# Modulation rows of an adaLN and mixture-of-experts kernel computed in four column groups of the PE array

## What was changed

Each matmul of a row job is cut into four of 128 columns, and the q-th writes its 4 useful rows to partitions 32q to 32q+3 of PSUM. `c_silu` becomes 128x32 per chunk, with 28 zero columns, cleared by VectorE before ScalarE's Silu writes the other four. A row is thus kept as 128 partitions x 128 with batch b of column block q on partition 32q+b. ScalarE's reads and the four VectorE steps that bound a gain (through `mod_tmp`) now work on 128x128 instead of 4x512. One 128x128 transpose turns a row to columns in place of four 4x128 ones, and a row is stored by four DMAs instead of one.

```diff
@@ -43,6 +43,7 @@
 S = 96
 DIV_MUL, DIV_SHIFT = 683, 16
 NOV = (K * T - 1) // S
+QUAD = 32
 NCOL = 56
 RING = 10
 TURNS = E // RING
@@ -104,7 +105,7 @@
         b2_bc = sb("b2_bc", [P, D])
         gate = sb("gate", [P, NC, E])
         c_raw = sb("c_raw", [P, NC, NB])
-        c_silu = sb("c_silu", [P, NC, NB])
+        c_silu = sb("c_silu", [P, NC, QUAD])
         mod_col = sb("mod_col", [P, 2, NC, NB])
         stats = sb("stats", [P, NT, 6])
         mv = sb("mv", [P, NT, 2])
@@ -131,9 +132,11 @@
         scatter_at = sb("scatter_at", [S, NCOL], U32)
         over_at = sb("over_at", [S, 2], U32)
 
-        mod_tmp = act[0:NB, :, :]
-        row_sa, row_ca = bc[0:NB, GB, 2, :], bc[0:NB, GB, 1, :]
-        row_of = [bc[0:NB, n, 3, :] for n in range(4)]
+
+
+        mod_tmp = act[:, :, 0:P]
+        row_sa, row_ca = bc[:, GB, 2, 0:P], bc[:, GB, 1, 0:P]
+        row_of = [bc[:, n, 3, 0:P] for n in range(4)]
 
         ring_g = [h[0:S, c, :].bitcast(F32) for h in (attn_hi, attn_lo) for c in range(NC)] + [
             norm[0:S, t, :] for t in range(PAIR)]
@@ -194,6 +197,7 @@
         mask_landed = sem("mask_landed")
         h2_written = [sem(f"h2_written{s}") for s in range(2)]
         bexp_landed = sem("bexp_landed")
+        silu_cleared = sem("silu_cleared")
         silu_done = sem("silu_done")
         hi_ready = sem("hi_ready")
         lo_ready = sem("lo_ready")
@@ -287,6 +291,11 @@
 
             return raw[:, s, :] if s < FIRST else bc[:, (SB, CB)[s - FIRST], :, :].rearrange("p b d -> p (b d)")
 
+        def store_row(queue, n):
+            for q in range(NC):
+                queue.dma_start(mod_rows[n, :, q * P:(q + 1) * P], row_of[n][q * QUAD:q * QUAD + NB, :]
+                                ).then_inc(mod_stored[n], 16)
+
         def slot3(s):
             return slot(s).rearrange("p (c n) -> p c n", c=NC)
 
@@ -333,10 +342,10 @@
                     sp.wait_ge(gains_ready, 1)
                 else:
                     sp.wait_ge(m_read, ROW[n] + 1)
-                sp.dma_start(mod_rows[n], row_of[n]).then_inc(mod_stored[n], 16)
+                store_row(sp, n)
 
             def broadcast(n):
-                sp.wait_ge(mod_stored[n], 16)
+                sp.wait_ge(mod_stored[n], NC * 16)
                 sp.dma_start(bc[:, n, :, :].rearrange("p b d -> p (b d)"),
                              mod_rows[n:n + 1].rearrange("a b d -> a (b d)").broadcast_to([P, NB * D])
                              ).then_inc(mod_landed[n], 16)
@@ -410,7 +419,8 @@
         def _(a):
             s = nc.scalar
             a.wait_ge(c_landed, 16)
-            s.activation(c_silu[:], c_raw[:], ACT.Silu).then_inc(silu_done, 1)
+            a.wait_ge(silu_cleared, 1)
+            s.activation(c_silu[:, :, 0:NB], c_raw[:], ACT.Silu).then_inc(silu_done, 1)
 
             def split_hi(u, slot, h):
                 c = slice(2 * h, 2 * h + 2)
@@ -421,14 +431,15 @@
                 s.copy(dst, src).then_inc(m_read, 1)
 
             def read_row(job, dst):
-                read_m(job, dst, ps_m[0:NB, job % 2, :])
+                read_m(job, dst, ps_m[:, job % 2, 0:P])
 
             def read_row_plus_1(job, dst):
                 a.wait_ge(m_done, job + 1)
-                s.activation(dst, ps_m[0:NB, job % 2, :], ACT.Copy, bias=1.0).then_inc(m_read, 1)
+                s.activation(dst, ps_m[:, job % 2, 0:P], ACT.Copy, bias=1.0).then_inc(m_read, 1)
 
             def read_col(job, n):
-                read_m(job, mod_col[:, n, :, :].rearrange("p c b -> p (c b)"), ps_m[:, job % 2, 0:NC * NB])
+                read_m(job, mod_col[:, n, :, :],
+                       ps_m[:, job % 2, 0:P].rearrange("p (c r) -> p c r", r=QUAD)[:, :, 0:NB])
 
             def modulate(n):
 
@@ -514,10 +525,10 @@
             a.wait_ge(x2_ready, NT)
             a.dma_start(b_exp, bexp).then_inc(bexp_landed, 16)
             a.wait_ge(gains_ready, 2)
-            a.dma_start(mod_rows[GB], row_of[GB]).then_inc(mod_stored[GB], 16)
+            store_row(a, GB)
             a.wait_ge(exp_in, 1)
             s.activation(w_tmp[:, 1, :], w_tmp[:, 0, :], ACT.Exp).then_inc(exp_done, 1)
-            a.wait_ge(mod_stored[GB], 16)
+            a.wait_ge(mod_stored[GB], NC * 16)
             a.dma_start(bc[:, GB, :, :].rearrange("p b d -> p (b d)"),
                         mod_rows[GB:GB + 1].rearrange("a b d -> a (b d)").broadcast_to([P, NB * D])
                         ).then_inc(mod_landed[GB], 16)
@@ -696,6 +707,7 @@
                                     ).then_inc(picks_ready, 1)
                     v.wait_ge(picks_ready, m + 1)
 
+            d.memset(c_silu[:], 0.0).then_inc(silu_cleared, 1)
             link(d.memset(before[:, 0, :], 0.0))
             for h in range(2):
                 for j in range(SPLIT):
@@ -1069,17 +1081,16 @@
                 if job >= 2:
                     pe.wait_ge(m_read, job - 1)
                 for c in range(NC):
-                    ins = t_.matmul(ps_m[0:NB, job % 2, :], c_silu[:, c, :], slot3(slot)[:, c, :],
-                                    start=(c == 0), stop=(c == NC - 1))
+                    for q in range(NC):
+                        ins = t_.matmul(ps_m[q * QUAD:(q + 1) * QUAD, job % 2, 0:P], c_silu[:, c, :],
+                                        slot3(slot)[:, c, q * P:(q + 1) * P],
+                                        start=(c == 0), stop=(c == NC - 1))
                 ins.then_inc(m_done, 1)
 
             def mod_columns(row, job):
 
                 pe.wait_ge(m_read, job - 1)
-                for c in range(NC):
-                    ins = t_.transpose(ps_m[:, job % 2, c * NB:(c + 1) * NB], row[:, c * P:(c + 1) * P],
-                                       ident[0:NB, 0:NB])
-                ins.then_inc(m_done, 1)
+                t_.transpose(ps_m[:, job % 2, 0:P], row, ident).then_inc(m_done, 1)
 
             def transposes(n):
                 pe.wait_ge(norm_ready, n + 1)
```

## The computation

```python
mod = (_silu(L0_c) @ L0_wmod).reshape(L0_c.shape[0], 6, 1, -1)
sa, ca, ga, sb, cb, gb = (mod[:, 0], mod[:, 1], mod[:, 2], mod[:, 3], mod[:, 4], mod[:, 5])
ga = (2 * (ga >= 0) - 1) * jnp.maximum(jnp.abs(ga), 0.25)
gb = (2 * (gb >= 0) - 1) * jnp.maximum(jnp.abs(gb), 0.25)
h = _layernorm(x, axis=-1) * (1 + ca) + sa
x = x + ga * _L0_attn_ref(h, L0_attn_w1, L0_attn_w2, L0_attn_b2, L0_attn_sparse_mask)
h = _layernorm(x, axis=-1) * (1 + cb) + sb
x = x + gb * _L0_ffn_ref(h, L0_ffn_gate_w, L0_ffn_expert_w, L0_ffn_expert_b)
return x
```

## Baseline

| | before |
|---|---|
| time, median of 3 runs | 269.69 us (269.43 to 269.79) |
| span of the profiled execution (its own time beside it is not recorded) | 268.2 us |
| PE busy | 203.4 us (76%) |
| VectorE busy | 198.6 us (74%) |
| ScalarE busy | 141.6 us (53%) |
| GpSimd busy | 141.0 us (53%) |
| mean granted TensorE clock, share of full speed | 0.844 |
| DMA | 66.96 MB, mean 250 GB/s |

### One profiled run, no edit

One profiled execution on the slowest core, in us unless ns is written; L12 is line 12 of the kernel. 1 busy time (PEld: TensorE's weight loads), 2 busy tenths in 40 slices (PEclk: granted clock), 3 DMA queues, 4 the chain that ended last, 5 costly groups with the idle time before them and its releaser, 6 DMA issues.

```text
span 268.2 us, 3229 instructions
## 1 busy us (share of the span) xinstructions
PE 203.4 (76%) x896; PEld 136.4 (51%) x896; DVE 198.6 (74%) x296; ACT 141.6 (53%) x223; POOL 141.0 (53%) x125
## 2 busy tenths in 40 slices
PE   0599999996876589441999999999999999950000
PEld 0484363644665477241667767677676776720000
DVE  0654763479999996871287989979899798924993
ACT  3402566496423012100298989889898898702420
POOL 0001010706998600346876878778787573663671
PEclk9999999998896555555599999999999999985555
DMA  6999807998153489902359999999999631029932
GB/s 163 399 392 384 323 0 286 424 356 330 60 195 98 176 288 381 396 5 66 95 156 359 334 328 377 354 368 351 383 372 339 257 123 38 20 69 328 363 149 100
DMA packets 19373, 66.96 MB, mean 250 GB/s; under 512 B 3424, under 2 KB 3552, under 8 KB 14624
## 3 DMA queue, kind: packets, MB, share of 16 engines
q1 hardware_dynamic: 15064, 57.29, 58.1%
q0 software_dynamic: 4096, 8.40, 9.4%
q10 hardware_dynamic: 200, 1.12, 1.0%
HBM read 60.47 MB, written 10.52 MB: 265 GB/s over the span
## 4 chain that ended last, share of the span: by engine, by line
PE 62%; DVE 20%; DMA 7%; issue 5%; ACT 3%; SPq 1%; POOLq 0%; DVEq 0%; ACTq 0%
PE ps_m L1063 11%; PE ps_m L1061 11%; PE ps_m L1062 11%; PE ps_m L1072 7%; PE ps_t L1214 5%; PE ps_t L1119 3%; DMA raw<-y_rows 2%; PE ps_y L1228 2%; DMA raw<-in_w2t 2%; DVE h L676 2%; DVE w_lo L607 2%; DVE raw L906 2%; DVE h L674 2%; PE ps_t L1061 2%; DVE stats L615 2%
## 5 line engine op out<-in xcount | busy, mean ns | idle before, releaser
L607 DVE TENSOR_TENSOR w_lo<-raw,w_hi 128x1024 fp32r<-128x1024 f32 x56 | 70.6, 1286 | 14.2 <-ACT w_hi L417 14.2
L417 ACT CAST w_hi<-raw 128x1024 fp32r<-128x1024 f32 x56 | 57.0, 1052 | 6.8 <-DMA raw<-in_w 3.0
L1061 PE MATMUL ps_m<-w_hi,ht_hi 128*96 128x512 f32 x128 | 52.9, 413 | 0.0
L1063 PE MATMUL ps_m<-w_hi,ht_lo 128*96 128x512 f32 x128 | 51.2, 400 | 0.0
L1062 PE MATMUL ps_m<-w_lo,ht_hi 128*96 128x512 f32 x128 | 51.1, 399 | 0.0
L854 DVE TENSOR_TENSOR ht_lo<-ps_t,ht_hi 128x384 fp32r<-128x384 f32 x32 | 17.7, 552 | 12.2 <-ACT ht_hi L556 6.7
L939 POOL TENSOR_SCALAR rstd<-mv 128x1 f32<-128x1 f32 (+1 forms) x10 | 5.1, 508 | 41.0 <-DVE mv L616 41.0
L1063 PEld LDWEIGHTS ps_m<-w_hi,ht_lo 128*96 128x96 f32 x128 | 21.1, 165 | 9.1 <-issue 0.6
L1062 PEld LDWEIGHTS ps_m<-w_lo,ht_hi 128*96 128x96 f32 x128 | 21.2, 166 | 6.8 <-issue 0.5
L1061 PEld LDWEIGHTS ps_m<-w_hi,ht_hi 128*96 128x96 f32 x128 | 21.2, 165 | 7.0
L1072 PE MATMUL ps_m<-raw,c_silu 128*4 128x512 f32 x48 | 21.4, 592 | 0.1
(11 more groups left out here) (143 smaller groups left out, 410.5 us busy)
## 6 DMA issues: line engine op xcount, KB each, us to landing
raw<-in_wexp SPq DMA_DIRECT2D x26, 1024.0 KB, 10.1
raw<-in_wmod SPq DMA_DIRECT2D x6, 1024.0 KB, 13.8
bc<-in_wexp SPq DMA_DIRECT2D x6, 1024.0 KB, 10.3
raw<-y_rows SPq DMA_DIRECT2D x8, 512.0 KB, 7.8
bc<-mod_rows SPq DMA_DIRECT2D x3, 1024.0 KB, 7.2
xs<-in_x SPq DMA_DIRECT2D x2, 1024.0 KB, 12.8
h_rows<-h SPq DMA_DIRECT2D x8, 256.0 KB, 2.1
out<-xs SPq DMA_DIRECT2D x8, 256.0 KB, 2.5
```

What stands on the lines that cost most here:

```text
L417: s.copy(w_hi[:, u % 2, c, :], slot3(slot)[:, c, :]).then_inc(hi_ready, 1)
L607: d.tensor_tensor(w_lo[:, j % 2, c, :], slot3(slot)[:, c, :], w_hi[:, j % 2, c, :].bitcast(F32), ALU.subtract).then_inc(lo_ready, 1)
L1061: t_.matmul(out_, l_hi(c), r_hi(c), start=(c == 0), stop=False)
L1063: ins = t_.matmul(out_, l_lo(c), r_hi(c), start=False, stop=(c == NC - 1))
```

## Measured

The edit saved 1.7% of the run time.

The changed kernel takes 265.06 us (264.51 to 265.80, 4 runs) against 269.74 us (269.43 to 269.85) of the kernel before: 4.68 us less, ratio 0.9825 with a 95% interval of 0.9806 to 0.9844. It is faster.

The account below looks back on a forecast made before the run. From 23 to 68 us no single engine limits: TensorE's row jobs, then a DMA stream to the last broadcast. Gain 3.8 us earlier, less 1.0 for store issues, about 3; sum put at about 3.3: 266.4 us, range 263.3 to 270.3.

Parts of the forecast that it names:

- No single engine is the limit from 23 to 68 us: From 23 to 68 us: TensorE's row jobs, then a DMA stream from first store to last broadcast; no single engine limits.
- Four column groups stream together: TensorE row jobs: columns cost about 0.9 us, so issue limits, about 2.6 us for 32 records.
- A row job saves 1.0 us: TensorE: each row job, 3.6 us before, gets 1.0 us shorter; two save 2.0 us up to the attention products.
- The rival, that the groups do not overlap and the kernel gets slower: TensorE: row jobs take 4.4 instead of 3.6 us, with extra store issues; kernel near 270.4 us; slower given 0.15.
- The gain is ready 3.8 us earlier: First gain row, ahead of its store: jobs 2.0, column transposes 0.4, ScalarE read 0.3, gain steps 1.1 us.
- The gain steps: VectorE's four steps on 4x512, 0.41 and 0.68 us each, 2.2 in all, should halve: 1.1 us.
- The jobs' term: TensorE, up to the attention products: two shorter row jobs save 2.0 us.
- The column transposes: TensorE, up to the attention products: 8 become 2, saving 0.4 us.
- Three more store issues cost 1.0 us: DMA issues at the first gain row's store: three more of 0.34 us each, 1.0 us against the gain.
- The last broadcast sets VectorE's second norm and so the end: Broadcast issued at 59.32 lands just ahead of VectorE's first scaled rows (67.80); about 3 us earlier, later stages only shift.
- TensorE's later jobs only have to keep up: TensorE's row jobs after the first two give at least about 3 us, so VectorE is not held elsewhere.

## Looking back

### Why the prediction was right on the time and wrong on the size and place of its main terms

**The main cause.** The kernel became 4.7 us faster (269.74 to 265.06 us, ratio 0.9825, 0.9806 to 0.9844) mostly because a modulation row now takes TensorE 1.08 us instead of 3.6. TensorE set the pace of this stretch in the kernel before: it was busy for 38.89 of the 39 us from 23 to 62, and five row jobs stood on its path. The first two rows, 2.21 instead of 7.03 us, feed the column factors, the attention tiles and the first gain, whose broadcast GpSimd and, through the two-deep `act` buffer, VectorE and ScalarE wait for. With each row job done three times in the new layout (2.8 us a job, 7.27 for the first two with an idle 1.54 us in them) the kernel took 268.78 us, ratio 0.9942 (0.9913 to 0.9971), so about 3.2 of the 4.7 us went back, give or take 0.9. With the jobs left short and ScalarE's first reads, the column transposes and the first gain's steps doubled, it took 266.27 us, ratio 0.9851 (0.9818 to 0.9884): about 0.7 us, give or take 1.0. The remaining 0.8 us is within these intervals; in part it can be that the tripled later jobs were still 0.8 us shorter each than the old ones.

**No single engine is the limit from 23 to 68 us: wrong up to 52 us.** The prediction split the stretch into a TensorE part ahead of the first store and a DMA stream behind it, and gave TensorE's later jobs no term. In the kernel before, the chain of work that ended last ran through TensorE alone up to 52.54 us, then through ScalarE's normalization and GELU to the split of the first expert weights at 55.22.

**Four column groups stream together: right. A row job saves 1.0 us: wrong, it saved 2.5.** The prediction took 0.08 us for each of 32 records, from 4x4 transposes that come at 0.65 us for 8, as a limit of issue, above the 0.9 us that it gave the columns themselves. The records came at 34 ns, four within 109 ns in the middle of a job, against 429 ns for one record of 512 columns: the columns were the limit and not the issue. So the tiny transposes were no bound for a stream of matmuls in alternating column groups. The Trainium skill, "TensorE: Matmul & The Clock Gate", section on packing small matmuls, says that matmuls in different column groups run together and gives 2.38 times for three groups at 512 columns; this trace agrees, with 3.3 times for four groups (3.6 to 1.08 us). The same section says that a load of weights overlaps running matmuls only when the row group differs; here all 32 loads of a job have the same rows and differ in the column group alone, each takes 105 to 111 ns, and they fit beside 32 matmuls in 1.08 us. They overlap all the same, and the measurement decides.

**The rival, that the groups do not overlap and the kernel gets slower: real in part, the price far too high.** With the four matmuls of each group in a row, instead of taking turns, a job took 2.43 us, not the 4.4 of that rival, and the kernel 266.13 us, ratio 0.9878. Even this order is 1.2 us shorter than the old job, and the starts of its records show two streams side by side for most of it: 24 records come 58 ns apart on average, where one at a time they come 109 ns apart. The price of 4.4 us rested on 128-column transposes at 136 ns a record; one at a time these matmuls need 109.

**The gain is ready 3.8 us earlier: nearly right, for partly wrong reasons.** The first store began 4.2 us earlier (39.99 to 35.81), 4.7 counted from the start of the first row job. The gain steps gave 1.15 us where 1.1 was forecast, 0.41 and 0.68 becoming 0.22 and 0.29. Of the 4.8 us that two jobs save, about 1.4 were lost to new waits: TensorE now stands idle 0.96 us for VectorE's first normalized rows and 0.40 for the next, and ScalarE reads the column factors only 3.4 us earlier, counted from the first job. The jobs' term was less than half of what was measured, and those waits were not in the sum. The column transposes gave 0.27 us where 0.4 was forecast.

**Three more store issues cost 1.0 us: right.** The four take 1.31 us in place of 0.34; the weight load behind them went out 3.2 us earlier where the store itself was 4.2 earlier.

**The last broadcast sets VectorE's second norm and so the end: wrong.** In the kernel before, VectorE's first scaled rows at 67.80 us followed its own statistics without a wait. The broadcast's issue moved 2.7 us, the time 4.7. With both second-norm broadcasts issued ahead of two 1 MB reloads, VectorE's 1.74 us of idle time went away, yet the kernel took 265.46 us, ratio 0.9831, no less than with the change alone. VectorE's two scaling steps then took 1.12 and 1.66 us beside GpSimd's addition instead of 0.76 and 0.75 behind it. The Trainium skill, "SBUF — State Buffer", summary of rules, warns that a VectorE operation with two SBUF inputs and a GpSimd operation that reads SBUF do not run together: the second to issue waits until the first is done. Each scaling step reads two SBUF tensors, and the trace agrees: the step of 1.66 us ends 0.55 us behind the end of GpSimd's addition, as does the one of 1.12 us behind GpSimd's multiplication. What goes with the pace of that stage is its start, ScalarE's first split of expert weights: 66.8 to 67.5 us lie between it and the first gather of sorted rows in the kernel before and in all the changed ones, where the distance from the first scaled rows varies from 52.8 to 54.2 us. That the split sets the pace is read from these distances; no run moved the split alone.

**TensorE's later jobs only have to keep up: right after the change, but they were part of the gain.** With the later jobs 1.4 us longer each (2.46 us) the time stayed, 265.23 us, ratio 0.9809 (0.9764 to 0.9853). (The interval would hide a cost of 0.8 us.) In the kernel before, however, TensorE held the split: VectorE waited 2.07 us for the third attention product and ScalarE 2.82 us for the fifth tile's transposes, and the split came 6.73 us behind GpSimd's first gain multiplication. After the change it comes 4.04 us behind it. So of the 6.3 us by which the split moved, 3.6 are the earlier landing of the gain and 2.7 are TensorE leaving that path, by this count; 0.7 us of it is lost again up to the gather. How the 2.7 us divide among attention's earlier start and the later jobs was not measured apart.

**The sum and the time.** The forecast of 266.4 us was 1.3 us too high, 3.3 us where 4.7 came. Its own terms give only 2.8 (3.8 less 1.0), rounded to 3, and no term stands for the rest of the 3.3. Row jobs that were sized at less than half their saving, no term for TensorE's own path, and a limit put on a transfer that does not bind erred on one side; the waits of 1.4 us that were left out erred on the other, so that the time came closer than the terms deserve. That is in part luck.

### What to carry to other kernels

Where TensorE is on the path that sets the time, as it was here, a matmul with few output rows, 4 of 128, is worth spreading over the four column groups, with neighbouring instructions in different groups: 3.6 to 1.08 us a job, against 2.43 with the groups one after another. The wide layout pays once more where its result is post-processed (four VectorE steps in 1.1 instead of 2.3 us), at the price of more DMA issues, 0.33 us each on the issuing engine. And an idle gap in front of a wait is no proof that the wait is the pace: compare starts from a common mark over several variants, and look for the event whose distance to a later mark stays constant. It is a candidate for the pace, to be tested by moving it alone.

### What the runs showed of the hardware

- 32 fp32 matmul records of 128 columns in alternating column groups, each with its own load of 32 columns of weights, took 1.08 us, 34 ns each; with the same groups in a row 2.43 us, 76 ns each. Within the job four records started per 109 ns in the first case, one or two in the second.
- At the lower level of the clock, 1.2 GHz, one such job took 1.90 us, with four records per 213 ns (the third job of the run with both broadcasts first).
- ScalarE's read of 128x128 from PSUM took 0.27 us against 0.57 for the same values as 4x512.
- After idle gaps on TensorE from 26 to 32 us the granted clock was 0.53 from 32 to 35 us, and the first attention product began at 0.43 us a record. The gaps alone do not explain it: in the run with doubled gain steps TensorE was busy for the same 8.44 us from 23 to 35, yet its clock stayed at 1.00 and that product ran at 0.23 us a step (its first records start 31.30, 31.63, 31.86). It did not move the split, which came 3.97 us behind GpSimd's gain multiplication in that run, against 4.04. In the run with both broadcasts first the clock was 0.77 from 23 to 35 us, and the split stood at 26.01 us after the first job, against 25.96.
- The changed kernels scatter more than the one before: 264.51 to 265.80 us against 269.43 to 269.85 in the same runs. Some of that can be the landing of the gain's broadcast, which came 7.3 to 8.7 us after its issue in the profiled executions; this was not traced further.
